# Time mix with the group mean taken out in the gathering products, the root by log and exp, and values spread by two single-pass products

## The chip, the cores and the metric

The kernel runs on one core of one Trainium2 chip. The metric is device time of one execution in microseconds (us), as the median of several runs. The profile is one more execution, recorded instruction by instruction. The engines are named as the profile names them: PE is TensorE (PEld its weight loads), DVE is VectorE, ACT is ScalarE, POOL is GpSimd and SP is SyncE, which issues most DMAs.

## What is computed

One layer of a perceiver model on 64 sequences of 32 tokens of 128 channels: x plus a cross attention, then x plus a time mix, then x plus a mixture of experts, each on a layer norm of x. The change touches the time mix alone. Cut to what matters there (16 heads of 8 channels, T = 32 steps):

```python
r, k, v, g = xr @ Wr, xk @ Wk, xv @ Wv, silu(xg @ Wg)
decay = exp(-exp(tdecay + tanh(xw @ td_w1) @ td_w2))
def step(S, inp):                                   # per head, S is 8 x 8
    kv = k_t[..., :, None] * v_t[..., None, :]
    y = einsum('bhi,bhij->bhj', r_t, S + u[None, :, :, None] * kv)
    return (d_t[..., None] * S + kv, y)
mu, var = yh.mean(-1), yh.var(-1)                   # over the 8 channels of a head
yn = (yh - mu) / sqrt(var + EPS) * ln_w + ln_b
return yn * g @ Wo
```

## The kernel before, in words

The program has three stages with a barrier between them: attention (to about 279 us of the profile), the time mix (to 478.6 us) and the experts. In the time mix channels lie on the 128 partitions and the 2048 tokens are worked in NB = 4 blocks of BLK = 512 columns. A block first mixes its input with the token before (`hidden`, five `mix` steps: PE product, DVE `mix_part`, POOL `mixed`), then makes six projections (`project`: decay1, r, k, v, decay2, g) that ACT takes out of PSUM. The 8 x 8 state of a head is worked as D = 8 passes j over full tiles: pass j holds the state's column j. In pass j (`state`) PE spreads value j of each head over the head's 8 channels, as a product of the mixed input with `v_weight` (columns of W_v copied out by POOL, L866); DVE multiplies by the key (`kv`, L1110) and runs a scan over time (`state`, L1115); POOL multiplies by the receptance (`read`, L893); PE sums over the head into bank Y with `to_column` (`y`, L1043, two passes later, LAG = 2). The current token's term is `bonus` (L1103).

After a block's last `y`, its group norm is worked while the next block runs: DVE adds Y and `bonus` (`sum`, L1123), PE averages over the head (`mean`, L1048), DVE subtracts (`y_cen`, L1130), ACT squares (L962), PE averages again (`variance`, L1052), ACT takes the root (L968), DVE takes the reciprocal in two halves (L1137) and multiplies (`norm`, L1142), ACT scales (L973), POOL gates (`gated`, L905), PE multiplies with W_o (`output`, L1057) and DVE adds to x (L1146). The last block has no next one, so its group norm runs alone at the stage's end.

Every engine walks the same hand-written list `order` and does its own part of each step, waiting on semaphores; each engine's instructions start in that order. Six products and eight state products share two PSUM banks in turn (`prod_no`): a product waits until the product two before it has been taken out. Beside this, the passes of the first 18 states carry other work: ACT casts a piece of the expert weights (L957) and POOL subtracts to get its low part (L899). Before the first block POOL prepares `to_column` (L863, L871), `v_weight` and zeroed tiles, while DVE makes the token differences `diff` (L1075) and `mixed_x` (L1080) that the first `hidden` product waits for.

Of the kernel before, what the change touches and what calls it, by code (L numbers as in the profile page):

```python
# [11 lines left out]
F32 = mybir.dt.float32  # L12
# [7 lines left out]
P = 128  # L20
C = 128
# [43 lines left out]
def perceiver_layer(nc, t, out):  # L65
# [4 lines left out]
    with ExitStack() as whole:  # L70
# [24 lines left out]
        same_head_mean = sb("same_head_mean", [P, P])  # L95

# [3 lines left out]
        mix_w2_last = sb("mix_w2_last", [TM, C])  # L100
# [97 lines left out]
        with ExitStack() as scope:  # L198
# [113 lines left out]
            def _(sp):  # L312
# [32 lines left out]
                sp.dma_start(mix_w2_last[:], mix_w2_rows[4 * TM:5 * TM, :]).then_inc(s_time_w_in, 16)  # L345
# [352 lines left out]
            def _(v):  # L698
# [6 lines left out]
                nc.vector.tensor_reduce(query_of[:], ident[:].rearrange("p (q n) -> p n q", n=N), AX.X, ALU.add)  # L705
                v.wait_ge(s_masks, 2)
# [57 lines left out]
        with ExitStack() as scope:  # L764
            def tile(name, shape):
# [5 lines left out]
            v_weight = tile("v_weight", [P, D, C])  # L771
            to_column = tile("to_column", [P, D, C])
            diff = tile("diff", [P, 2, BLK])
            mixed_x = tile("mixed_x", [P, BLK])
            mix_hidden = tile("mix_hidden", [P, BLK])
            mix_hidden_last = tile("mix_hidden_last", [TM, BLK])
            mix_part = tile("mix_part", [P, 2, BLK])
            mixed = tile("mixed", [P, 2, 5, BLK])
            decay_hidden = tile("decay_hidden", [TD, BLK])
# [3 lines left out]
            value = tile("value", [P, BLK])  # L783
# [7 lines left out]
            y_sum, y_cen, y_sq, y_std = [x_sq[:, TPB * k:TPB * k + TPB, :].rearrange("p t c -> p (t c)") for k in range(4)]  # L791
            y_norm, y_affine, y_gated, decay_exp = [x_cen[:, TPB * k:TPB * k + TPB, :].rearrange("p t c -> p (t c)")
                                                    for k in range(4)]
            y_rstd = y_std

            names = """s_params_turned s_params s_vweight s_tocolumn s_diff s_mixed_x s_hidden s_hidden_out
                s_mix s_mix_out s_mixed s_dhidden s_dexp s_decay s_decay_cut
                s_recep s_key s_value s_gate s_bonus_in s_bonus s_kv s_state s_read s_y s_y_sum
                s_mean s_y_cen s_y_sq s_var s_y_std s_y_rstd s_y_norm s_y_affine s_y_gated s_out
                s_x2 s_read_zero""".split()  # L800
            (s_params_turned, s_params, s_vweight, s_tocolumn, s_diff, s_mixed_x, s_hidden, s_hidden_out,
             s_mix, s_mix_out, s_mixed, s_dhidden, s_dexp, s_decay, s_decay_cut,
             s_recep, s_key, s_value, s_gate, s_bonus_in, s_bonus, s_kv, s_state, s_read, s_y, s_y_sum,
             s_mean, s_y_cen, s_y_sq, s_var, s_y_std, s_y_rstd, s_y_norm, s_y_affine, s_y_gated, s_out,
# [53 lines left out]
            def _(pool):  # L858
# [49 lines left out]
            def _(act):  # L908
# [7 lines left out]
                for s in order:  # L916
# [8 lines left out]
                    elif s[0] == "project":  # L925
# [13 lines left out]
                        elif s[2] == "v":  # L939
                            if n:  # L940
                                act.wait_ge(s_bonus, n)
# [820 lines left out]
```

## Time and profile before

| what | value |
|---|---|
| median of 3 runs | 674.94 us (674.17 to 675.16) |
| the profiled execution's own time | 677.61 us |
| its span, first to last instruction | 675.9 us |
| time mix, last layer norm block to last sum into x | about 281 to 478.6 us |
| busy in the whole span: PE, DVE, ACT, POOL | 80%, 63%, 49%, 55% |
| mean granted TensorE clock | 0.905 |

The profiled execution lies 2.67 us above the median. A busy engine of this profile may be waiting inside an instruction: the time printed for an instruction runs from its start to its end, also where it stood still for another engine. [...]

### The profile page before, as it was taken

How to read it: one execution, taken by the hardware profiler on the slowest of the kernel's cores; microseconds unless marked ns; L12 is line 12 of the kernel's file. 1: busy time of each engine (PE TensorE's matmuls, PEld its weight loads, DVE VectorE, ACT ScalarE, POOL GpSimd, SP SyncE). 2: the span in 40 equal slices, each digit the busy share in tenths (PEclk: the TensorE clock that was granted, in tenths of full speed). 3: DMA queues.
4: the chain of work that ended last, by engine and by line, in shares of the span. 5: the costliest groups of instructions: out<-in, count | busy, mean ns of one | idle time of the engine just before them, and what ended most of it. 6: DMA issues, size and time to landing. Idle time of an engine off the chain costs nothing. (4 is left out here: it accounts for less than half of the span.)

```text
span 675.9 us, 14702 instructions
## 1 busy us (share of the span) xinstructions
PE 538.1 (80%) x4426; PEld 355.7 (53%) x4426; DVE 424.6 (63%) x799; ACT 332.2 (49%) x1007; POOL 374.0 (55%) x721
## 2 busy tenths in 40 slices
PE   1889999999999999458887899874284677777792
PEld 1457777777777777322222232221263566766692
DVE  6257787778877787643857949596638133333346
ACT  2468888888888887123216142320252233333350
POOL 3126666666766665253694855633465656656540
PEclk9989999999999999756989989998567679999897
DMA  9014563222222220000000000000010111111116
GB/s 216 26 32 137 186 159 90 78 71 72 75 78 72 74 63 26 1 0 0 0 1 0 0 0 1 0 0 0 22 41 1 30 41 41 44 40 44 35 37 186
DMA packets 57640, 34.17 MB, mean 51 GB/s; under 512 B 4298, under 2 KB 56356, under 8 KB 57604
## 3 DMA queue, kind: packets, MB, share of 16 engines
q1 hardware_dynamic: 55108, 28.60, 15.0%
q0 software_dynamic: 2496, 5.12, 2.8%
q8 instruction: 19, 0.31, 0.2%
q14 instruction: 17, 0.14, 0.1%
HBM read 29.05 MB, written 4.65 MB: 50 GB/s over the span
## 5 line engine op out<-in xcount | busy, mean ns | idle before, releaser
L558 ACT ACTIVATE probs<-psum,neg_max 128x289 f32<-128x289 f32 x256 | 125.8, 498 | 34.7 <-DVE neg_max L726 34.7
L726 DVE TENSOR_REDUCE neg_max<-psum 128x1 f32<-128x289 f32 (+1 forms) x192 | 95.4, 552 | 44.8 <-PE psum L660 44.8
L610 PE MATMUL psum<-ident,probs 128*128 128x128 f32 x512 | 83.2, 286 | 1.6 <-ACT probs L558 1.3
L610 PEld LDWEIGHTS psum<-ident,probs 128*128 128x128 f32 x512 | 59.4, 152 | 26.8 <-issue 24.7
L893 POOL TENSOR_TENSOR read<-recep,state 128x496 f32<-128x496 f32 x32 | 44.6, 1396 | 39.6 <-DVE state L1115 39.6
L1380 POOL DMA_INDIRECT y_rows<-x_sq,dest_row x39 | 38.3, 983 | 40.3 <-DVE x_sq L1699 34.0
L456 POOL TENSOR_TENSOR inv_spread<-quad_of,inv_sum 128x128 f32<-128x128 f32 x64 | 25.5, 399 | 56.5 <-DVE inv_sum L722 56.5
L660 PE MATMUL psum<-kT,q_heads 32*128 32x289 f32 x512 | 49.8, 459 | 0.9 <-ACT probs L558 0.9
L558 ACT ACTIVATION_READ_ACCUMULATOR probs<-psum,neg_max 128x1 f32 x256 | 50.5, 197 | 0.0
L1586 PE MATMUL psum<-w_down,w_gate 128*128 (+1 forms) x234 | 36.3, 295 | 16.3 <-DVE x_sq L1699 16.3
L1115 DVE TENSOR_TENSOR_SCAN state<-decay,kv 128x512 f32<-128x512 f32 x32 | 48.1, 1502 | 1.1
L1373 POOL DMA_INDIRECT xs<-x_rows,source_row x39 | 37.8, 968 | 11.8 <-issue 9.0
L732 DVE COPY pT<-psum 128x512 f32<-128x512 f32 x64 | 43.6, 681 | 0.7 <-PE psum L610 0.7
L734 DVE COPY pT_own<-psum 97x512 f32<-97x512 f32 x64 | 43.6, 681 | 0.0
L1043 PE MATMUL psum<-read,to_column 128*128 128x512 f32 x64 | 35.7, 642 | 9.3 <-POOL read L893 9.2
L1586 PEld LDWEIGHTS psum<-w_down,w_gate 128*128 128x128 f32 (+1 forms) x234 | 31.9, 207 | 19.5 <-issue 19.4
L633 PE MATMUL psum<-pT,v_in 128*32 128x128 f32 x1024 | 41.2, 279 | 0.4 <-ACT o_rows L530 0.4
L1699 DVE COPY x_sq<-psum 128x128 f32<-128x128 f32 x39 | 11.4, 292 | 45.8 <-remote 27.1
L537 ACT COPY pT<-psum 128x512 f32<-128x512 f32 x64 | 39.4, 615 | 0.0
L617 PE MATMUL psum<-ident,probs 128*97 128x128 f32 x256 | 38.6, 274 | 0.0
L996 PE MATMUL psum<-mixed,v_weight 128*128 128x512 f32 x64 | 34.9, 627 | 4.0 <-ACT gate L953 3.3
L1692 DVE TENSOR_TENSOR ex_hidden<-w_up,psum 128x352 f32<-128x352 f32 x39 | 20.3, 521 | 26.4 <-PE psum L1562 10.6
(259 smaller groups left out, 1273.3 us busy)
## 6 DMA issues: line engine op xcount, KB each, us to landing
k_in<-in_ctx SPq DMA_DIRECT2D x64, 128.0 KB, 2.5
v_in<-in_ctx SPq DMA_DIRECT2D x64, 128.0 KB, 2.5
w_gate<-in_L_ffn_Wg SPq DMA_DIRECT2D x1, 1408.0 KB, 6.6
w_up<-in_L_ffn_Wu SPq DMA_DIRECT2D x1, 1408.0 KB, 6.8
x_res<-in_x SPq DMA_DIRECT2D x4, 256.0 KB, 3.6
v_own<-in_ctx SPq DMA_DIRECT2D x2, 512.0 KB, 8.0
w_down<-in_L_ffn_Wd SPq DMA_DIRECT2D x2, 512.0 KB, 5.4
x_rows<-x_cen SPq DMA_DIRECT2D x4, 256.0 KB, 2.3
```

What stands on the lines that cost most here:

```text
L537: nc.scalar.copy(pT[:, par, 0, :], bank[PT_BANK[0]]).then_inc(s_pT0_out, 1)
L558: last = nc.scalar.activation(probs_of(par, gr), bank[S_BANK[gr]][:, 0:KEYS], ACT.Exp, bias=neg_max[:, par, gr:gr + 1], accum_out=row_sum[ ...
L610: last = pe.transpose(bank[PT_BANK[h]][:, P * (2 * k + c):P * (2 * k + c) + P], probs_of(par, 2 * h + k)[:, P * c:P * c + P], ident[:])
L617: last = pe.transpose(OWN_BANK[0:OWN_ROWS, P * gr:P * gr + P], probs_own(par, gr), ident[:])
L633: pe.matmul(O_OUT[rows, :], v_in[:, u, c, rows], pT[:, par, gr // 2, P * (2 * (gr % 2) + c):P * (2 * (gr % 2) + c) + P], start=(c == 0), s ...
L660: last = pe.matmul(bank[S_BANK[gr]][:, 0:KEYS], q_heads[rows, par].rearrange("p h n -> p (h n)"), kT[rows, par, :], start=True, stop=True)
L726: nc.vector.tensor_reduce(neg_max[:, par, start:end], psum[:, start:end, 0:KEYS], AX.X, ALU.max, negate=True).then_inc(s_max, 1)
L732: nc.vector.tensor_copy(pT[:, 1 - par, 1, :], bank[PT_BANK[1]]).then_inc(s_pT1_out, 1)
L734: nc.vector.tensor_copy(pT_own[0:OWN_ROWS, 1 - par, :], OWN_BANK[0:OWN_ROWS, :]).then_inc(s_own_out, 1)
L893: g.tensor_tensor(read[:, q % (LAG + 1)].rearrange(SEQ, n=N)[:, :, 1:N], recep[:, par].rearrange(SEQ, n=N)[:, :, 1:N], state[:, q % (LAG + ...
L1115: nc.vector.tensor_tensor_scan(state[:, q % (LAG + 1)], decay[:, par], kv[:, q % 2], 0.0, ALU.mult, ALU.add).then_inc(s_state, 1)
L1586: last = pe.matmul(Y_BANK[:, 0:C], ex_hidden_T[0:size, i % 2, P * c:P * c + P], w_down[0:size, bass.ds(col + C * c, C)], start=(c == 0), s ...
```

## The change

The mean over a head is no longer subtracted in a step of its own. `to_column` holds -1/8 at all channels of a head and 1 - 1/8 at its own, so that the eight `y` products sum y minus its head mean in PSUM; the bonus term is added into the same bank by one more product with `centre` = identity minus mean (`add_bonus`, pass 4). What is left of the norm is: ACT copies Y and squares Y (`centre`), PE averages (`variance`), ACT takes log and then exp with scale -0.5 for the reciprocal root, DVE multiplies (`norm`). The DVE steps `sum` and `mean` and both reciprocals are gone, and so is the PE step `mean`. The later steps come in passes 0, 2, 3 and 5 of the next block instead of 0 to 7.

The values are projected once per block (`project v`, now first) and written by ACT twice: rounded to the single-pass type float32r (`value_high`) and exactly (`value`). POOL subtracts to `value_low` (also float32r). A state product is now two accumulated single-pass products with a 0/1 matrix `spread_value` in place of one float32 product. `v_weight` and its wait on the weights' DMAs are gone; POOL builds `spread_value`, `centre` and the full `to_column` before the first block. A new small mask `place_in_head` is made by DVE at the start of the program. Two small tiles move to other partitions.

```diff
+                nc.vector.tensor_reduce(place_in_head[:], ident[:].rearrange("p (h d) -> p d h", h=H), AX.X, ALU.add)
...
             for n in range(NB):
+                order.append(("project", n, "v"))
+                if n:
+                    order.append(("y", n - 1, D - 2))
                 order.append(("project", n, "decay1"))
                 if n:
-                    order.append(("y", n - 1, D - 2))
-                order.append(("project", n, "r"))
-                if n:
-                    order += [("y", n - 1, D - 1), ("sum", n - 1)]
-                order += [("project", n, k) for k in ("k", "v", "decay2", "g")]
+                    order += [("y", n - 1, D - 1), ("centre", n - 1)]
+                order += [("project", n, k) for k in ("r", "k", "decay2", "g")]
...
-                        order += [(name, n - 1) for name, when in (("mean", 0), ("variance", 1), ("inverse0", 2), ("inverse1", 3),
-                                                            ("norm", 4), ("gated", 5), ("output", 7))
+                        order += [(name, n - 1) for name, when in (("variance", 0), ("norm", 2), ("gated", 3), ("output", 5))
                                   if j == when]
                     if j == 1:
                         order.append(("bonus", n))
+                    if j == 4:
+                        order.append(("add_bonus", n))
...
-            order += [(name, NB - 1) for name in ("sum", "mean", "variance", "inverse0", "inverse1", "norm", "gated", "output")]
+            order += [(name, NB - 1) for name in ("centre", "variance", "norm", "gated", "output")]
...
-                g.memset(to_column[:], 0.0).then_inc(s_read_zero, 1)
-                pool.wait_ge(s_time_w_in, 16 * TIME_W_DMAS)
+                g.tensor_scalar(own_part[:], head_of[:], 1.0 - 1.0 / D, None, ALU.mult)
+                g.tensor_scalar(to_column[:], same_head_mean[:].unsqueeze(1).broadcast_to([P, D, C]), -1.0, None,
+                                ALU.mult).then_inc(s_read_zero, 1)
+                pool.wait_ge(s_read_zero, 1)
+                g.tensor_tensor(spread_value[:], same_head[:].unsqueeze(1).broadcast_to([P, D, C]),
+                                place_in_head[:].unsqueeze(2).broadcast_to([P, D, C]), ALU.mult).then_inc(s_spread_value, 1)
+                g.tensor_tensor(centre[:], ident[:], same_head_mean[:], ALU.subtract)
                 for j in range(D):
-                    last = g.tensor_copy(v_weight[:, j, :].rearrange("p (h i) -> p h i", h=H),
...
+                    last = g.tensor_copy(to_column[:, j, :].rearrange("p (h j) -> p h j", h=H)[:, :, j], own_part[:])
...
+                    elif s == ("project", n, "v"):
+                        pool.wait_ge(s_value, n + 1)
...
+                        g.tensor_tensor(value_low[:], value[:], value_high[:].bitcast(F32), ALU.subtract).then_inc(s_value_low, 1)
...
+                            nc.scalar.copy(value_high[:], source)
                             nc.scalar.copy(value[:], source).then_inc(s_value, 1)
...
+                    elif s[0] == "centre":
+                        act.wait_ge(s_y, D * n + D)
...
+                        nc.scalar.copy(y_cen[:], Y).then_inc(s_y_cen, 1)
...
+                        nc.scalar.activation(y_sq[:], Y, ACT.Square).then_inc(s_y_sq, 1)
...
-                        nc.scalar.activation(y_std[:], POST, ACT.Sqrt, bias=gn_eps[:]).then_inc(s_y_std, 1)
+                        nc.scalar.activation(y_rstd[:], POST, ACT.Ln, bias=gn_eps[:]).then_inc(s_y_log, 1)
+                        act.wait_ge(s_y_log, n + 1)
+                        nc.scalar.activation(y_rstd[:], y_rstd[:], ACT.Exp, scale=-0.5).then_inc(s_y_rstd, 1)
...
-                        product(s, v_weight[:, s[2], :], mixed[:, par, 2, :])
+                        pe.wait_ge(s_value_low, n + 1)
+                        bank_free(s)
+                        pe.matmul(prod_bank(s), spread_value[:, s[2], :], value_high[:], start=True, stop=False)
+                        pe.matmul(prod_bank(s), spread_value[:, s[2], :], value_low[:], start=False, stop=True).then_inc(s_prod, 1)
...
-                        pe.matmul(POST, same_head_mean[:], y_sum[:], start=True, stop=True).then_inc(s_mean, 1)
+                    elif s[0] == "add_bonus":
+                        pe.wait_ge(s_bonus, n + 1)
+                        pe.matmul(Y, centre[:], bonus[:, par], start=False, stop=False)
...
-                        nc.vector.reciprocal(y_rstd[:, part], y_std[:, part]).then_inc(s_y_rstd, 1)
```

## Rows read from the trace of the kernel before

**Rows 1.** The chain of work that ended last: its earliest piece (start us, us, what).

```profile
478.91 0.70 DVE ln_sum L138
```

**Rows 2.** Instructions grouped by line: busy us, mean ns | idle before, releaser.

```profile
L996 PE MATMUL psum<-mixed,v_weight 128*128 128x512 f32 x64 | 34.9, 627 | 4.0 <-ACT gate L953 3.3 <-ACT x_cen L944 0.7
L1137 DVE RECIPROCAL x_sq<-x_sq 128x256 f32<-128x256 f32 x8 | 13.7, 1726 | 2.6 <-ACT x_sq L968 2.6
```

**Rows 3.** Durations by line, ns: min/median/max, first and last start, form.

```profile
L893 POOL TENSOR_TENSOR read<-recep,state x32: 1232/1246/2167, 322.0 to 461.7; 128x496 f32<-128x496 f32 x32
L1115 DVE TENSOR_TENSOR_SCAN state<-decay,kv x32: 1224/1308/2117, 320.7 to 459.1; 128x512 f32<-128x512 f32 x32
L881 POOL TENSOR_TENSOR mixed<-mix_part,ln_T x20: 1255/1264/2190, 305.3 to 432.3; 128x512 f32<-128x512 f32 x20
```

**Rows 4.** Timeline, block 1: start us, us, engine, line, operation, out and in.

```profile
369.23 1.72 DVE L1137 RECIPROCAL x_sq<-x_sq 128x256 f32<-128x256 f32 x1
369.39 1.25 POOL L893 TENSOR_TENSOR read<-recep,state 128x496 f32<-128x496 f32 x1 [3.08 <-DVE state L1115]
...
379.06 0.93 POOL L899 TENSOR_TENSOR up_low<-w_up,up_high 128x352 fp32r<-128x352 f32 x1
...
379.28 1.80 DVE L1115 TENSOR_TENSOR_SCAN state<-decay,kv 128x512 f32<-128x512 f32 x1
```

**Rows 5.** Stretches: us, busy PE PEld DVE ACT POOL, granted clock, DMA.

```profile
333.30:351.64 18.34, 16.32 (x29) 4.25 (x28) 11.74 (x13) 0.59 (x1) 18.26 (x14) 0.91 0.00 1
...
372.75:393.01 20.26, 17.01 (x35) 5.52 (x34) 16.00 (x17) 2.55 (x5) 18.92 (x15) 0.87 0.00 0
...
414.42:432.38 17.96, 15.90 (x37) 4.99 (x35) 15.60 (x16) 1.40 (x2) 14.59 (x11) 1.00 0.00 0
...
449.91:462.92 13.01, 7.21 (x20) 2.84 (x20) 11.31 (x12) 0.81 (x1) 9.56 (x6) 1.00 0.00 0
```

**Rows 6.** Stretches again, from a block's last read to the next block's first kv.

```profile
351.64:358.51 6.87, 6.06 (x13) 2.34 (x14) 1.45 (x3) 4.96 (x7) 2.24 (x4) 1.00 0.00 1
...
393.01:400.53 7.52, 7.52 (x16) 2.89 (x15) 1.44 (x2) 3.67 (x6) 2.24 (x4) 0.90 0.00 0
...
432.38:438.39 6.01, 5.87 (x13) 2.33 (x14) 1.44 (x2) 3.67 (x6) 1.35 (x2) 1.00 0.00 0
```

**Rows 7.** Timeline, projections of block 1: product decay2, table load; and an Exp.

```profile
354.53 1.12 PE L996 MATMUL psum<-decay_hidden,decay_w 64*128 64x512 f32 x2
...
355.24 1.28 ACT L944 ACT_TABLE_LOAD   x1
...
437.15 0.63 ACT L949 ACTIVATE decay<-x_cen 128x512 f32<-128x512 f32 x1
```

**Rows 8.** Timeline, experts' stage: single-pass products of 352 columns, one after another.

```profile
563.42 0.32 PE L1562 MATMUL psum<-gate_high,xs_low 128*128 x1
563.58 0.32 PE L1560 MATMUL psum<-up_high,xs_high 128*128 x1
```

**Rows 9.** Timeline, before block 0: POOL's copies and DVE's differences.

```profile
295.12 2.94 POOL L866 COPY v_weight<-w_time 128x128 f32<-128x128 f32 x8
...
295.55 0.68 DVE L1075 TENSOR_TENSOR diff<-ln_T 128x496 f32<-128x496 f32 x1 [1.90 <-ACT params L914]
...
296.45 0.75 DVE L1080 SCALAR_TENSOR_TENSOR mixed_x<-diff,params,ln_T 128x512 f32<-128x512 f32 x1
```

**Rows 10.** Timeline, start of the program: a mask made by DVE.

```profile
3.24 0.37 DVE L705 TENSOR_REDUCE query_of<-ident 128x32 f32<-128x128 f32 x1
```

**Rows 11.** Timeline, group norm of the last block.

```profile
464.20 0.69 DVE L1123 TENSOR_TENSOR x_sq<-psum,bonus 128x512 f32<-128x512 f32 x1 [2.60 <-PE psum L1043]
...
468.68 0.69 ACT L968 ACTIVATE x_sq<-psum,gn_eps 128x512 f32<-128x512 f32 x1 [1.22 <-PE psum L1052]
469.40 3.37 DVE L1137 RECIPROCAL x_sq<-x_sq 128x256 f32<-128x256 f32 x2 [2.60 <-ACT x_sq L968]
472.80 0.69 DVE L1142 TENSOR_TENSOR x_cen<-x_sq 128x512 f32<-128x512 f32 x1
```

More of the change, by code:

```diff
@@ L95, in perceiver_layer @@
         same_head_mean = sb("same_head_mean", [P, P])
+        place_in_head = sb("place_in_head", [P, D])
         mix_w1 = sb("mix_w1", [P, 5 * TM])
         mix_w2 = sb("mix_w2", [P, C])
-        mix_w2_last = sb("mix_w2_last", [TM, C])
+        mix_w2_last = sb("mix_w2_last", [TD + TM, C])[TD:TD + TM, :]
         decay_w1 = sb("decay_w1", [P, TD])
@@ L770, in perceiver_layer @@
             gn_eps = tile("gn_eps", [P, 1])
-            v_weight = tile("v_weight", [P, D, C])
+            spread_value = scope.enter_context(nc.sbuf_tensor("spread_value", [P, D, C], F32R))
+            value_high = scope.enter_context(nc.sbuf_tensor("value_high", [P, BLK], F32R))
+            value_low = scope.enter_context(nc.sbuf_tensor("value_low", [P, BLK], F32R))
             to_column = tile("to_column", [P, D, C])
+            own_part = tile("own_part", [P, H])
+            centre = tile("centre", [P, C])
             diff = tile("diff", [P, 2, BLK])
@@ L941, in _ @@
                                 act.wait_ge(s_bonus, n)
+                                act.wait_ge(s_value_low, n)
+                                act.wait_ge(s_prod, prod_no[("state", n - 1, D - 1)] + 1)
+                            nc.scalar.copy(value_high[:], source)
                             nc.scalar.copy(value[:], source).then_inc(s_value, 1)
@@ L989, in _, with bank_free @@
                 by_no = {no: key_ for key_, no in prod_no.items()}
-                def product(key_, lhsT, rhs, rows=P):
+                def bank_free(key_):
                     no = prod_no[key_]
@@ L995, in product @@
                         pe.wait_ge(*freed_by(by_no[no - 2]))
+                def product(key_, lhsT, rhs, rows=P):
+                    bank_free(key_)
                     pe.matmul(prod_bank(key_)[0:rows, :], lhsT, rhs, start=True, stop=True).then_inc(s_prod, 1)
@@ L1024, in _ @@
                             pe.wait_ge(s_dhidden, n + 1)
-                            product(("decay2", n), decay_w2[:], decay_hidden[:])
+                            product(("decay2", n), decay_w2[:], decay_hidden)
                         else:
@@ L1116, in _ @@
                                                      ALU.mult, ALU.add).then_inc(s_state, 1)
-                    elif s[0] == "sum":
-                        v.wait_ge(s_y, D * n + D)
-                        v.wait_ge(s_bonus, n + 1)
-                        if n:
-                            v.wait_ge(s_y_cen, n)
-                            v.wait_ge(s_mean, n)
-                        nc.vector.tensor_tensor(y_sum[:], Y, bonus[:, par], ALU.add).then_inc(s_y_sum, 1)
-                    elif s[0] == "mean":
-                        v.wait_ge(s_mean, n + 1)
-                        v.wait_ge(s_y_sum, n + 1)
-                        if n:
-                            v.wait_ge(s_y_norm, n)
-                            v.wait_ge(s_y_sq, n)
-                        nc.vector.tensor_tensor(y_cen[:], y_sum[:], POST, ALU.subtract).then_inc(s_y_cen, 1)
-                    elif s[0] in ("inverse0", "inverse1"):
-                        half = int(s[0][-1])
-                        part = slice(BLK // 2 * half, BLK // 2 * (half + 1))
-                        v.wait_ge(s_y_std, n + 1)
-                        if n:
-                            v.wait_ge(s_y_norm, n)
-                        nc.vector.reciprocal(y_rstd[:, part], y_std[:, part]).then_inc(s_y_rstd, 1)
                     elif s[0] == "norm":
-                        v.wait_ge(s_y_rstd, 2 * n + 2)
+                        v.wait_ge(s_y_cen, n + 1)
+                        v.wait_ge(s_y_rstd, n + 1)
                         if n:
```

55 lines of the change are left out of this document (23 added, 32 removed).

## The prediction, made before the changed kernel ran

> **What bounds the kernel now.** I read the chain of work that ended last first. Its earliest piece starts at 478.91 us, behind the time mix [rows 1]; the chain says nothing about the stage that is changed, but it says that what follows is a chain of its own that starts with the stage's last sum, so a shorter time mix is passed on whole. For the stage itself I went to the timeline, block by block, and then to the durations.
>
> By the timeline DVE looks like the limit: in the passes of blocks 1 and 2 it hardly idles, and the reciprocals that go cost 13.7 us, eight of 1.73 [rows 2]. The reader should not stop there. A scan takes 1.22 us at best and up to 2.12; `read` 1.23 to 2.17, `mixed` 1.26 to 2.19 [rows 3]. The long ones are waits inside an instruction: a scan that starts at 379.28 while POOL's `up_low` runs until 379.99 takes 1.80, that is, it begins in truth when POOL ends [rows 4]. A reciprocal beside a `read` leaves it at 1.25 [rows 4]. So DVE operations with two inputs in SBUF (scan, `norm`, `diff`, `mixed_x`) and POOL's operations shut each other out, while those that read PSUM or one input don't.
>
> With that I add up the exclusive work between the end of a block's scan 3 and the end of its last `read` [rows 5]. Block 1: five reads at 1.246, four low parts at 0.93 [rows 4], four `mixed` and `gated` at 1.26, four scans at 1.224, `norm` at 0.69 [rows 11]: 21.8 us, in a stretch of 20.3. Block 2 has no low parts left there: 18.1 in 18.0. Block 3 has neither low parts nor `mixed`: 13.1 in 13.0. (A little over 100%, as neighbours overlap by their starts.) Block 0 shows POOL busy 18.26 of 18.34. **The late passes of all blocks are bound by what DVE and POOL exclude each other from, and the reciprocals are no part of that.**
>
> **The change part by part.** The sum is made against the profiled execution, 677.61 us, and carried to the median, which lies 2.67 lower.
>
> *Start.* `place_in_head` is one more DVE reduce like `query_of`, 0.37 [rows 10], ahead of the first layer norm: +0.35 (0 to 0.37, if the norm waits for its data anyway).
>
> *POOL's preparation.* Eight copies of 0.37 on the mean (2.94 in all) go [rows 9]. In their place, and in that of a memset, come a fill of `to_column` from SBUF, 1024 columns, and `spread_value`, 1024 columns from two inputs. At the rate of `read` (1.246 for 496) the second takes 2.5 us; the first at most 2.9, the copies' rate, and perhaps half of it for one start in place of eight. As the memset ahead of the copies falls away, they run from somewhat before 295.12 to about 299, just where DVE makes `diff` (295.55), one short operation more, and `mixed_x`, done at 297.20, for which the first `hidden` product waits and nothing covers [rows 9]. Short copies let these slip through; passes of 2 us don't. `diff` waits for the fill, the next for `spread_value`, and `mixed_x` ends near 300.4: +3.2 (0 if DVE slips through, 3.7 at most).
>
> *Projections.* A state product was two passes of a float32 product, 627 ns each on the mean [rows 2], about 1.1 us together; single-pass products follow one another every 0.16 us for 352 columns [rows 8], so 0.23 for 512, and 0.65 for both with a drain of 0.16 to 0.2 (0.32 is printed for one). In the passes that hides behind the exclusive work; before pass 0 it is on the path: -0.45. ACT's wait for the last `y` (`centre`) now stands ahead of r, k, decay2 and g in ACT's queue: behind it are the copies that free the banks, so PE waits too. The new chain from the last `read`: `y` 1.25, copy and square 1.2, r's copy 0.6, decay2 1.2 with its start [rows 7], Exp 0.75, state product 0.65: 5.65. Today it takes 6.87 (a table load of 1.28 among it [rows 7], which stays), 7.52 (at clock 0.90) and 6.01 [rows 6]. I take -0.6, -1.0 and -0.4, and -0.5 in block 0, where v and r pass in another order: -2.5 (0 to -4). POOL's `value_low` (1.26) is queued behind the last low part and `mixed`; it ends 3.5 us after `read`, and the state product needs it at 5.0: nothing, and one for one beyond those 1.5.
>
> *Passes.* DVE loses 2 x 1.73 + 0.67 in the passes of blocks 1 to 3 and 0.69 ahead of them. Only what stands before scan 3 counts: the first reciprocal lies between scan 2 and kv 3. In block 1 kv 3 then waits for its product, held by `hidden`, and the low part of pass 2 falls behind scan 3: +0.3. Block 2: 0.6 earlier, and `norm` (0.69) leaves the full stretch: -1.4. Block 3, with no `hidden`: 1.7 and 0.7: -2.4. Block 0 has no group norm beside it, but loses the gap in which POOL stood idle: +0.4. `add_bonus` takes the place of the PE step `mean`, one product each. Sum -3.1 (0 to -6).
>
> *Last group norm.* Today it is 8.6 us from the sum's start to `norm` [rows 11]. After: copy and square 1.2, `variance` 1.15, log 0.69 (as the root [rows 11]), exp 0.63 [rows 7], hand-overs 0.25, and a table load between log and exp, 1.28: 5.2. -3.5. No Ln is in this trace. A load is shown to start as soon as ACT is free, during the product it waits for (355.24, while decay2 runs to 355.65 [rows 7]), so a load ahead of the log is hidden; one ahead of the exp is not. Bounds: -4.8 with no load, -2.2 with both open. I take one, because Exp behind another function paid one in [rows 7].
>
> [...]
>
> *Clock.* PE does less: 32 state products at half the passes. The stretches of blocks 0 and 1 already show 0.91 and 0.87; block 3, with PE busy 7.21 of 13.01, shows 1.00 [rows 5]. The lower level in one projection phase cost about 1.5 (7.52 against 6.01 [rows 6]). I take one more such phase and 0.5 in the last `y` and `variance`: +2.0 (0 to +10).
>
> Sum: 0.35 + 3.2 - 2.5 - 3.1 - 3.5 + 2.0 = -3.55. Profiled 674.1, median **671.4**.
>
> **The rivals.**
> *DVE is the bound after all.* For it: DVE busy 16.00 of 20.26 and 15.60 of 17.96 [rows 5], nearly no idle around. Then each of the three blocks gains its 4.1 us in the passes, 12.4 in place of 3.1: 662.1. Against it: the sums above, which fill the stretches without the reciprocals.
>
> *The clock, slower.* Place: the three projection phases, a chain of products and ACT copies with no cover. At the lower level y, r, k, decay2 and the state product take double, some 3.5 us a phase beyond what ACT hides: 10.5 in place of 2.0: 679.9. It decides from the point where two of the three phases fall. For it: the drops to 0.91 and 0.87 come late in the passes, as PE waits on POOL, and PE will wait more. Against it: block 3's 1.00.
>
> *One table for log and exp.* Then the load between them is not made: 671.4 - 1.28 = 670.1.
>
> *The preparation finds room.* If DVE's differences slip through, -3.2: 668.2.
>
> **How the numbers follow.** Forecast as summed 0.50 (its own range 667.5 to 674.5), DVE bound 0.13, clock 0.17, one table 0.12, room in the preparation 0.08. The measurement tells about 0.2% (1.35 us) from no change. Faster holds most of the forecast (0.36), DVE, table and preparation (0.31 together): 0.67. Same: 0.11 of the forecast and a third of the clock: 0.17. Slower: the rest, 0.16. The range leaves out most of the DVE case and the worse half of the clock's: 665.0 to 678.5.
>
> **What would show it.** Right: from scan 3's end to the last `read` the four stretches keep their lengths within 1 us, but for `norm`'s 0.7 in blocks 2 and 3; scans still print up to 2.1; `mixed_x` ends 2.8 to 3.7 later after its `diff` could start; an ACT_TABLE_LOAD lies between log and exp in the last block, whose `norm` starts 5.2 after the last `y`; state products print 0.3 to 0.4 per pass. Wrong: passes shorter by 4 us a block (DVE), a granted clock of 0.50 across projections (clock), `value_low` ending after the Exp, which would put POOL on the projections' path, or a fill of `to_column` far longer than `read`'s rate.

## The result and the profile after

The changed kernel takes 663.69 us (median of ten executions, 659.41 to 668.87) against 674.56 for the kernel before beside it (672.25 to 676.11): ratio 0.984, 95% interval 0.980 to 0.988. A second comparison gave 661.05 against 672.75, ratio 0.981 (0.977 to 0.985). The forecast was 671.4: the direction was right, the gain of some 11 us was three times the 3.6 forecast, and the time lies below the range of 665.0 to 678.5. The profiled execution of the changed kernel took 661.77 us with a span of 660.1; it lies 1.9 under its median where the one before lay 2.67 over its own, so the two traces differ by 15.8 us, some 5 more than the medians.

Where these 15.8 us lie, stage by stage, from the same points in both traces (us; the forecast's terms beside them):

| stretch | before | after | change | forecast |
|---|---|---|---|---|
| start of the program to the first `diff` | 295.55 | 296.10 | +0.55 | +0.35 |
| `diff` to block 0's first `kv` | 24.38 | 22.56 | -1.82 | +2.7 (preparation +3.2, projection -0.5) |
| last `read` to the next block's first `kv`, three times | 20.40 | 17.83 | -2.57 | -2.0 |
| first `kv` to last `read`, four blocks | 122.59 | 116.43 | -6.16 | -3.1 |
| last `read` to the last `norm` | 9.88 | 6.39 | -3.49 | -3.5 |
| last `norm` to the end | 203.10 | 200.79 | -2.31 | 0 |
| clock, a term of its own | | | | +2.0 |

The rest of the chain starts earlier by as much as the time mix shortens, as with [rows 1]; this row of the chain of work of the changed kernel stands where that one stood:

```profile
465.42 0.70 DVE ln_sum L139
```

The stretches from the end of a block's scan 3 to the end of its last `read`, for the changed kernel (us, busy PE, PEld, DVE, ACT, POOL, granted clock, DMA); they answer to [rows 5]:

```profile
331.15:350.05 18.90, 15.94 (x32) 5.19 (x31) 12.48 (x13) 1.65 (x4) 18.90 (x15) 0.91 0.00 1
371.21:390.80 19.59, 16.93 (x40) 6.33 (x40) 13.34 (x15) 1.76 (x4) 19.51 (x15) 0.91 0.00 0
409.70:425.90 16.20, 15.87 (x42) 6.25 (x41) 12.94 (x15) 1.37 (x3) 16.20 (x12) 1.00 0.00 1
441.31:452.92 11.61, 7.68 (x25) 3.41 (x23) 9.91 (x10) 0.00 (x0) 9.20 (x6) 1.00 0.01 1
```

The reader should go to the POOL column. In blocks 0 to 2 POOL now prints work in every part of the stretch (19.51 of 19.59, 16.20 of 16.20). Before it did so in block 0 alone: 18.26 of 18.34, then 18.92 of 20.26, 14.59 of 17.96 and 9.56 of 13.01 [rows 5]. The gaps were there to be read, and the change closed most of them. How POOL fills block 2, from the timeline (start us, us, engine, line, operation):

```profile
410.02 1.24 POOL L903 TENSOR_TENSOR read<-recep,state 128x496 f32<-128x496 f32 x1
411.23 1.26 POOL L915 TENSOR_TENSOR x_cen<-x_cen,gate 128x512 f32<-128x512 f32 x1
412.45 2.18 POOL L886 TENSOR_TENSOR mixed<-mix_part,ln_T 128x512 f32<-128x512 f32 x1
```

A `mixed` of 1.26 prints 2.18: 0.92 of it is the wait for a scan, less than the scan's own 1.22. The pattern of `mixed` and `read` repeats to the end of the stretch. Five reads, four `mixed`, one `gated` and four waits of 0.92 make 6.23 + 5.04 + 1.26 + 3.68 = 16.21: the 16.20 of the stretch.

The projections, last `read` to first `kv` (same columns); they answer to [rows 6]:

```profile
350.05:356.51 6.46, 5.74 (x14) 2.32 (x14) 0.75 (x1) 5.54 (x9) 3.46 (x4) 1.00 0.00 0
390.80:396.49 5.69, 5.66 (x14) 2.32 (x14) 0.76 (x2) 4.26 (x8) 3.46 (x4) 1.00 0.00 0
425.90:431.58 5.68, 5.51 (x13) 2.32 (x14) 0.75 (x1) 3.96 (x8) 2.57 (x3) 1.00 0.00 0
```

The preparation, from the timeline; it answers to [rows 9]:

```profile
295.24 2.77 POOL L869 TENSOR_SCALAR to_column<-same_head_mean 128x1024 f32<-128x1024 f32 x1
296.10 0.71 DVE L1099 TENSOR_TENSOR diff<-ln_T 128x496 f32<-128x496 f32 x1 [1.90 <-ACT params L924]
296.73 0.17 DVE L1100 TENSOR_SCALAR diff<-ln_T 128x16 f32<-128x16 f32 x1
296.93 0.75 DVE L1104 SCALAR_TENSOR_TENSOR mixed_x<-diff,params,ln_T 128x512 f32<-128x512 f32 x1
298.09 1.89 POOL L872 TENSOR_TENSOR spread_value<-same_head,place_in_head 128x1024 fp32r<-128x1024 f32 x1
```

DVE's three operations run at their usual lengths beside the fill, and `spread_value` comes after them. The last group norm, ScalarE and the `norm` behind it; it answers to [rows 11]:

```profile
455.30 1.28 ACT L984 ACT_TABLE_LOAD   x1
456.59 0.69 ACT L984 ACTIVATE x_sq<-psum,gn_eps 128x512 f32<-128x512 f32 x1
457.30 1.28 ACT L986 ACT_TABLE_LOAD   x1
458.59 0.63 ACT L986 ACTIVATE x_sq<-x_sq 128x512 f32<-128x512 f32 x1
459.31 0.69 DVE L1146 TENSOR_TENSOR x_cen<-x_sq 128x512 f32<-128x512 f32 x1 [7.71 <-ACT x_sq L986]
```

Two table loads: the one ahead of the log lies beside the variance product, the one ahead of the exp is open, as forecast.

### The profile page after: what moved, and what is told of

Same layout as the page of the kernel before. It is cut to its first block and busy times, and to the rows that moved or that the text cites. A ratio compares the mean times of both kernels' runs of the same rounds, so it can differ in the third digit from the quotient of the medians.

```text
span 660.1 us, 14684 instructions
## 1 busy us (share of the span) xinstructions
PE 523.7 (79%) x4426; PEld 355.9 (54%) x4426; DVE 407.9 (62%) x784; ACT 342.8 (52%) x1022; POOL 383.2 (58%) x720
## 5 line engine op out<-in xcount | busy, mean ns | idle before, releaser
L1377 POOL DMA_INDIRECT xs<-x_rows,source_row x39 | 37.8, 968 | 11.8 <-issue 9.3
L886 POOL TENSOR_TENSOR mixed<-mix_part,ln_T 128x512 f32<-128x512 f32 x20 | 32.7, 1637 | 4.1 <-DVE mix_part L1113 4.1
```

## The experiments

Theory E is the prediction's (the late passes are bound by POOL's operations and the DVE scans that shut each other out), D says that DVE's time is the bound, P that PE's queue is. Each time is compared with the kernel before on the same chip; the changed kernel's own ratio is 0.981 to 0.984.

**The changed kernel again** (no edit).

> The changed kernel once more, beside the three below on the same chip. Two theories of why its gain of 10.9 us in the medians is larger than the 3.6 forecast: (clock) part of it is a granted clock that happens to be higher, so that the changed kernel's runs spread over some 8 us and the long ones show a lower granted clock (659.4 at 0.909, 667.6 at 0.886 in the comparison); (work) the spread is small against the gain and every run stays below the kernel before. Expected by the first: a ratio anywhere from 0.977 to 0.992 with a low clock in the long runs; by the second: 0.984 with a spread of some 3 us.

661.05 us, 657.48 to 665.12, ratio 0.981 (0.977 to 0.985). The work theory holds for the gain (every execution lies below every one of the kernel before), the clock theory for the spread. Its profiled execution shows where a slower one loses: projections of block 2,

```profile
390.66:398.58 7.92, 7.89 (x16) 2.76 (x16) 0.76 (x2) 4.27 (x8) 3.46 (x4) 0.84 0.00 0
```

the same stretch of the program that took 5.69 at clock 1.00 in the other trace. The stretch from `diff` to block 0's first `kv` tells the same. Kernel before, changed kernel, changed kernel again:

```profile
295.55:319.93 24.38, 20.27 (x28) 5.60 (x28) 5.94 (x10) 5.33 (x9) 9.99 (x21) 0.58 0.00 0
```

```profile
296.10:318.66 22.56, 18.40 (x28) 5.04 (x28) 5.87 (x9) 5.54 (x10) 12.93 (x18) 0.67 0.00 0
```

```profile
294.68:318.65 23.97, 19.80 (x28) 5.38 (x28) 5.88 (x9) 5.54 (x10) 12.96 (x18) 0.58 0.00 0
```

At the same clock, 0.58, the change gains 0.41 there, not 1.82; the rest was the clock's. So the table above is one execution: this second trace gains -0.4, -0.3, -5.3 and -2.6 in the four kinds of stretches between `diff` and the last `norm`, 8.7 us in all, the first 14.0. The medians' 11 to 12 lie between.

**Root and reciprocals back in the changed kernel**, behind scans 1 and 2.

```diff
-  nc.scalar.activation(y_rstd[:], POST, ACT.Ln, bias=gn_eps[:])
-  nc.scalar.activation(y_rstd[:], y_rstd[:], ACT.Exp, scale=-0.5)
+  nc.scalar.activation(y_rstd[:], POST, ACT.Sqrt, bias=gn_eps[:])
...
+  elif s[0] in ("inverse0", "inverse1"):
+      nc.vector.reciprocal(y_rstd[:, part], y_rstd[:, part])
```

> The changed kernel with Sqrt on ScalarE and two reciprocals on VectorE in place of the log and exp; everything else as changed. The reciprocals come after scan 1 and scan 2, ahead of norm. Price in the last group norm by the rows: 2 x 1.73 in place of a table load of 1.28 and an exp of 0.63, +1.55. Theory E (the prediction's: the late passes are bound by what VectorE and GpSimd exclude each other from): a reciprocal costs only ahead of scan 3, hidden in block 1, +1.5 in block 2, +2.5 in block 3: +5.5 against the changed kernel. Theory D (VectorE is the bound throughout): +3.46 in each of blocks 1 to 3, +12. Theory P (TensorE's queue sets the passes, as its instructions in block 2 of the changed kernel follow each other every 3.4 us per pass): VectorE has room, +1.6.

678.32 us, ratio 1.006 (1.003 to 1.009): 17 us more than the changed kernel, beyond every theory. The timeline of block 2 shows what none of them had priced:

```profile
410.74 1.73 DVE L1143 RECIPROCAL x_sq<-x_sq 128x256 f32<-128x256 f32 x1
412.56 0.69 DVE L1149 TENSOR_TENSOR x_cen<-x_sq 128x512 f32<-128x512 f32 x1
413.28 0.81 ACT L989 ACTIVATE x_cen<-x_cen,params 128x512 f32<-128x512 f32 x1 [10.36 <-DVE x_cen L1149]
414.11 1.28 ACT L933 ACT_TABLE_LOAD   x1
415.41 0.60 ACT L933 ACTIVATE mix_hidden<-psum 128x512 f32<-128x512 f32 x1
416.65 1.21 PE L1038 MATMUL psum<-mix_hidden,mix_w 32*128 32x512 f32 x1 [5.98 <-ACT small_hidden L934]
```

`norm` comes behind both reciprocals; ScalarE's affine step waits for it for 10.36 us and stands ahead of the Tanh of `hidden` in ScalarE's queue, which then loads another table; PE waits 5.98 us for `mix_hidden`. So this was no clean measure of the reciprocals, and I repeated it with the steps where the kernel before has them.

**The same with the passes of the kernel before.**

```diff
-  ("inverse0", 1), ("inverse1", 2), ("norm", 2), ("gated", 3), ("output", 5)
+  ("inverse0", 2), ("inverse1", 3), ("norm", 4), ("gated", 5), ("output", 7)
```

> As undo_log (Sqrt and two reciprocals in the changed kernel), but norm, gated and output stand in the passes of the kernel before (reciprocals after scans 2 and 3, norm after scan 4, output after scan 7), so that ScalarE's affine step, which waits for norm, no longer stands ahead of the Tanh of hidden in its queue. Theory Q (most of undo_log's 17 us came from that queue: norm late by 5.7 us, Tanh and all mix products behind it): the loss shrinks to the mirror of log_alone, 0.4 in block 1, 1.5 in block 2, 2.1 in block 3, 1.5 in the last group norm: +5.5 against the changed kernel. Theory D (VectorE's time itself): +12 or more, as in undo_log.

672.55 us, ratio 0.999 (0.996 to 1.003): some 11 over the changed kernel, 6 less than with the early places. The late stretches of blocks 1 to 3, and the projections of blocks 2 and 3:

```profile
367.70:387.98 20.28, 15.91 (x34) 6.38 (x33) 16.01 (x17) 2.38 (x5) 18.95 (x15) 0.82 0.00 0
411.00:428.97 17.97, 16.43 (x36) 6.75 (x37) 15.72 (x16) 0.81 (x1) 14.62 (x11) 0.80 0.00 0
448.43:461.43 13.00, 6.86 (x22) 2.85 (x21) 11.31 (x11) 0.81 (x1) 9.56 (x6) 1.00 0.00 0
...
387.98:396.59 8.61, 8.58 (x17) 2.61 (x16) 0.75 (x1) 4.91 (x10) 3.46 (x5) 0.83 0.00 0
428.97:438.01 9.04, 9.01 (x18) 2.95 (x17) 0.75 (x1) 5.33 (x10) 2.61 (x3) 0.84 0.00 0
```

These are the stretches of the kernel before, to 0.02 us: 20.26, 17.96, 13.01 [rows 5]. So in these late stretches the whole difference is the reciprocals with the later places of `norm` and what follows it; the value products and the centring are no part of it. In blocks 1 to 3 they cost 0.7, 1.8 and 1.4 us there, and POOL has its gaps back (14.62 of 17.97). The first `kv` to the last `read` is longer than in the changed kernel by 0.8, 0.2, 3.0 and 2.1, the last group norm by 1.4. Block 0 has no group norm beside it, so its 0.8 is not the reciprocals'; the others make 6.7. Against the second trace of the changed kernel, whose clock in the early passes of block 2 was 0.88 as here and not 1.00, they make 5.0 (0.4, 2.0, 2.1 and 0.5). That brackets Q's 5.5 and is far from D's 12. The other part of the 11 us stands in the projections: 8.61 and 9.04 at clock 0.83 and 0.84 for 5.69 and 5.68 at 1.00. All twelve executions of this kernel have a mean granted clock of 0.885 to 0.896, the changed kernel's 0.886 to 0.910. The kernel before has 0.904 to 0.920 beside it with the same reciprocals, so they alone don't lower it; what does stays open.

**Log and exp alone in the kernel before.**

```diff
-  nc.scalar.activation(y_std[:], POST, ACT.Sqrt, bias=gn_eps[:])
+  nc.scalar.activation(y_std[:], POST, ACT.Ln, bias=gn_eps[:])
+  nc.scalar.activation(y_rstd[:], y_std[:], ACT.Exp, scale=-0.5)
...
-  nc.vector.reciprocal(y_rstd[:, part], y_std[:, part])
```

> The kernel before with only the log and exp in place of the root and the two reciprocals; mean, centring and float32 value products as before. Theory E: -1.55 in the last group norm, -1.7 in block 3 (a reciprocal stands ahead of scan 3), -0.6 in block 2: -4 against the kernel before. Theory D: -1.55 and 3.46 in each of blocks 1 to 3, -12. Theory P: -1.6, as VectorE had room.

670.86 us, ratio 0.9965 (0.994 to 0.9995). By the trace the whole is near E's: first `kv` to last `read` 34.15, 30.33 and 22.43 in blocks 1 to 3, that is -0.35, -1.5 and -2.1 where E had 0, -0.6 and -1.7, and from the root to `norm` 2.66 in place of 4.12, -1.46. The places are not E's. It had all of the passes' share ahead of scan 3; but with only the reciprocals gone from DVE, the late stretches of blocks 1 to 3 are 20.05, 16.96 and 11.95 for 20.26, 17.96 and 13.01 [rows 5]. Blocks 2 and 3:

```profile
412.27:429.23 16.96, 15.95 (x38) 5.33 (x36) 14.40 (x15) 1.40 (x2) 14.56 (x11) 1.00 0.00 0
445.73:457.68 11.95, 8.21 (x23) 3.10 (x21) 10.26 (x10) 0.81 (x1) 9.56 (x6) 0.97 0.00 0
```

In block 3 two rows show how. The kernel before has a reciprocal ahead of the next `kv` and scan, and POOL's `read` waits for that scan; with log alone it waits 1.05 us less:

```profile
449.83 1.73 DVE L1137 RECIPROCAL x_sq<-x_sq 128x256 f32<-128x256 f32 x1
453.44 1.61 POOL L893 TENSOR_TENSOR read<-recep,state 128x496 f32<-128x496 f32 x1 [2.21 <-DVE state L1115]
```

```profile
448.20 1.61 POOL L893 TENSOR_TENSOR read<-recep,state 128x496 f32<-128x496 f32 x1 [1.16 <-DVE state L1117]
```

The 5.4 us don't all arrive: the projection of block 2 took 8.67 here at a granted clock of 0.89, where the kernel before took 7.52 at 0.90 [rows 6].

**One float32 value product in the changed kernel.**

```diff
-  pe.matmul(prod_bank(s), spread_value[:, s[2], :], value_high[:], start=True, stop=False)
-  pe.matmul(prod_bank(s), spread_value[:, s[2], :], value_low[:], start=False, stop=True)
+  product(s, spread_value[:, s[2], :], value[:])
```

> The changed kernel with one float32 product of the unsplit value per state pass in place of the two single-pass products; no high and low part of the value is made. Theory E: the product is on the path only before pass 0 of each block, 4 x 0.45 = +1.8, less what the split's own copy on ScalarE gives back (0.6 in front of the first pass, mostly hidden): +1 to +2. Theory P: a pass takes 0.45 us longer in each of the 7 passes of the four blocks: +8 to +14. Theory D: as E.

663.25 us, ratio 0.987 (0.983 to 0.992), +2.2 in the medians. The projection of block 3 (block 2's took 6.09 too) and the late stretch of block 2:

```profile
428.66:434.75 6.09, 6.05 (x14) 2.33 (x14) 0.75 (x1) 4.66 (x8) 1.36 (x3) 1.00 0.00 0
```

```profile
412.36:428.66 16.30, 16.30 (x40) 6.01 (x40) 13.41 (x14) 0.59 (x1) 15.07 (x11) 1.00 0.00 1
```

0.4 a projection, as forecast (0.45), and nothing to speak of in the late stretches: 16.30 and 11.61 for 16.20 and 11.61 in blocks 2 and 3, with each state product some 0.4 us longer (1.13 from start to end in block 2 for 0.73). P falls. Ahead of scan 3 the longer product does show: from the first `kv` to the last `read` blocks 0 to 3 take 0.4, 0.3, 1.7 and 0.0 us more than in the changed kernel's first trace, 0.4, 0.5, 0.7 and 0.0 more than in its second.

**Idle work on DVE, and on POOL**, behind the scan, or behind the read, of the passes 3 to 6 of every block of the changed kernel.

```diff
+  if 3 <= s[2] <= 6:
+      nc.vector.reciprocal(idle_out[:], ln_T[:, 0:96])
```

```diff
+  if 3 <= s[2] <= 6:
+      g.tensor_tensor(idle_out[:], ln_T[:, 0:272], ln_T[:, 272:544], ALU.mult)
```

> The changed kernel with one idle reciprocal of 128x96 (one input in SBUF, by the rows of 128x256 about 0.65 us) on VectorE behind the scans of passes 3 to 6 of every block, 16 in all, 10.4 us of VectorE time. Theory E (late passes bound by what VectorE's scans and GpSimd exclude each other from, VectorE with slack): blocks 0 to 2 keep their lengths within 0.5 us, block 3 at most +1.2: 0 to +3 in all. Theory D (VectorE is the bound): +8 to +10.

> The changed kernel with one idle product of 128x272 (two inputs in SBUF, at read's rate about 0.68 us) on GpSimd behind the reads of passes 3 to 6 of every block, 16 in all, 10.9 us of GpSimd time. Theory E: GpSimd is busy without a gap in the late passes of blocks 0 to 2, so 2.7 us come on top in each of them, and 1 to 2.7 in block 3: +9 to +11. Theory D: GpSimd has room behind VectorE, 0 to +3.

DVE's 16 operations of 0.723 us are 11.6 us of work; the kernel took 663.93 us (ratio 0.985, 0.982 to 0.989). POOL's 16 of 0.757 (the median; those that wait for a scan print more) are 12.1; that kernel took 674.39 (ratio 1.002, 0.9997 to 1.0045). Blocks 2 and 3 with idle work on DVE:

```profile
408.67:425.46 16.79, 15.87 (x42) 6.26 (x41) 15.65 (x19) 1.67 (x3) 14.47 (x12) 1.00 0.00 0
440.87:453.48 12.61, 7.69 (x25) 3.41 (x23) 11.16 (x14) 0.00 (x0) 8.37 (x6) 0.99 0.00 1
```

and on POOL:

```profile
414.91:433.73 18.82, 16.72 (x40) 6.30 (x40) 13.77 (x15) 1.07 (x2) 18.74 (x15) 0.91 0.00 0
449.15:463.06 13.91, 7.92 (x25) 3.33 (x23) 9.87 (x10) 0.00 (x0) 13.83 (x10) 1.00 0.01 1
```

With DVE's work the four blocks grow by 0.1, 0.0, 0.6 and 1.0 us between first `kv` and last `read`, with POOL's by 2.8, 3.6, 3.7 and 2.3. E is confirmed, D falls. DVE has room, but not without end: in blocks 2 and 3 a fifth and a third of the idle work show.

**Table loads by hand** in the changed kernel.

```diff
+  def table(no):
+      nc.scalar.add_instruction(mybir.InstLoadActFuncSet(
+          act_func_set_id=no, name=nc.get_next_instruction_name(), engine=mybir.EngineType.Activation))
...
   nc.scalar.activation(decay[:, par], decay_exp[:], ACT.Exp, scale=-1.0).then_inc(s_decay, 1)
+  table(18)
...
   nc.scalar.activation(gate[:, par], source, ACT.Silu).then_inc(s_gate, 1)
+  if n:
+      table(6)
```

By the kernel's text number 18 goes in ahead of Silu and number 6 ahead of log and exp; number 0 goes in the same way ahead of `hidden`'s Tanh from block 1 on. What each one served stands in the trace below.

> The changed kernel with ScalarE's table loads placed by hand: one table with both log and exp ahead of each log, the table of exp and tanh ahead of hidden's Tanh, Silu's table right behind decay2's second Exp. Theory T (the load of 1.28 us between log and exp comes from the automatic placing alone): no load between them, norm 3.9 us behind the last y in place of 5.2, and no load ahead of decay2's Exp in block 1 (0.8 us on the path of that projection): -2.1 us, ratio to the kernel before 0.98. Theory U (the load between them is needed or hidden elsewhere): the same time as the changed kernel. [...]

659.76 us, ratio 0.979 (0.976 to 0.983); the interval overlaps the changed kernel's, so by the time alone the 2 us can't be told. The trace shows T at both places, the last group norm,

```profile
454.01 0.69 ACT L998 ACTIVATE x_sq<-psum,gn_eps 128x512 f32<-128x512 f32 x1 [1.22 <-PE psum L1092]
454.73 0.63 ACT L1000 ACTIVATE x_sq<-x_sq 128x512 f32<-128x512 f32 x1
```

with `norm` 5.02 us behind the last `read` for 6.39, and the projection of block 1, 5.69 for 6.46. Which functions one load served, from ScalarE's timeline of this run, between the projections of block 1 and those of block 2 (L925 is the edit's load):

```profile
352.12 0.63 ACT L973 ACTIVATE decay<-x_cen 128x512 f32<-128x512 f32 x1
352.77 1.28 ACT L925 ACT_TABLE_LOAD   x1
354.06 0.60 ACT L978 ACTIVATE gate<-psum 128x512 f32<-128x512 f32 x1
354.68 1.28 ACT L925 ACT_TABLE_LOAD   x1
...
356.36 0.68 ACT L998 ACTIVATE x_sq<-psum,gn_eps 128x512 f32<-128x512 f32 x1
357.07 0.63 ACT L1000 ACTIVATE x_sq<-x_sq 128x512 f32<-128x512 f32 x1
...
365.23 1.28 ACT L925 ACT_TABLE_LOAD   x1
366.53 0.60 ACT L944 ACTIVATE mix_hidden<-psum 128x512 f32<-128x512 f32 x1
...
385.54 0.59 ACT L951 ACTIVATE small_hidden<-psum 64x512 f32<-64x512 f32 x1 [0.79 <-PE psum L1034]
...
391.12 0.69 ACT L968 ACTIVATE x_cen<-psum,params 128x512 f32<-128x512 f32 x1 [0.54 <-PE psum L1034]
391.84 0.64 ACT L973 ACTIVATE decay<-x_cen 128x512 f32<-128x512 f32 x1
392.49 1.28 ACT L925 ACT_TABLE_LOAD   x1
```

Behind `table(18)` at 352.77 comes the Silu (L978); behind `table(6)` at 354.68 the log (L998) and the exp (L1000), 0.71 us from start to start; behind `table(0)` at 365.23 the Tanhs (L944, L951) and both Exps (L968, L973), with no other load until 392.49. The time mix has 11 loads in this trace, all at L925, where the changed kernel's has 13. The changed kernel's own loads, four of 1283 ns ahead of the log and four ahead of the exp, come from how they were placed: here no load lies between log and exp in any of the four blocks.

**GpSimd's low parts out of the passes** of the changed kernel.

```diff
-  if 1 <= q <= len(splits):
-      g.tensor_tensor(low, exact, high.bitcast(F32), ALU.subtract)
+  if q == D * NB - 1:
+      low_parts(range(3 * (NB - 1), len(splits) - 1))
...
   g.tensor_tensor(value_low[:], value[:], value_high[:].bitcast(F32), ALU.subtract)
+  if n:
+      low_parts(range(3 * n - 3, 3 * n))
```

> The changed kernel with GpSimd's 18 low parts of the experts' weights (0.93 us each, two 0.55) taken out of the passes: three each behind value_low in the projections of blocks 1 to 3, where GpSimd idles 3 us, eight behind the last read, where it idles 8 us, one behind the last gated. Theory E (the late passes are bound by GpSimd's operations and the scans that wait for them): blocks 0 and 1 lose 3 to 4 low parts each behind scan 3, so their stretches fall from 18.9 and 19.6 to about 16, and early passes lose 0 to 1 a block: -6 to -9 against the changed kernel, ratio to the kernel before about 0.971. Theory P (TensorE's queue sets these passes, busy 15.9 of 18.9 and 16.9 of 19.6): the stretches cannot fall below TensorE's own 16 to 17, -4 at most. Both fall if a low part in a projection delays the decay cut or the first read.

651.46 us, ratio 0.970 (0.967 to 0.973), 10 to 12 under the changed kernel by the medians (8 to 10 by the ratios) and 20 under the kernel before. Late stretches of blocks 0 to 2:

```profile
328.29:343.18 14.89, 13.92 (x32) 4.89 (x31) 12.31 (x13) 2.24 (x5) 14.81 (x10) 1.00 0.01 2
363.05:379.02 15.97, 14.89 (x40) 5.96 (x40) 14.21 (x15) 2.30 (x5) 15.89 (x11) 1.00 0.00 1
396.96:414.63 17.67, 17.56 (x42) 6.79 (x41) 13.65 (x15) 1.15 (x3) 13.39 (x11) 0.90 0.00 0
```

Blocks 0 and 1 lose 4.0 and 3.6, as E says. Block 2, which had no low part there, is 1.5 longer at clock 0.90: now PE is busy 17.56 of 17.67 and POOL 13.39. That PE is the next bound is read from these shares; no run tests it.

> hand_tables and low_moved together. If the two gains lie in different places (tables: last group norm and block 1's projection; low parts: late passes of blocks 0 and 1) they add: -2.1 and -6 to -9 against the changed kernel, ratio to the kernel before about 0.967.

652.25 us, ratio 0.969 (0.967 to 0.972): no better than the low parts alone. The tables' gain is in its trace (`norm` 5.02 behind the last `read`, projections of 5.69 to 5.70), but late stretches of 17.91 and 18.26 in blocks 1 and 2 with the clock at 0.90 and 0.91 take it back in that execution. Whether 2 us are there on the mean stays open.

**The preparation.** `spread_value` ahead of the fill; then the fill in its place, but started together with `diff`.

```diff
+  g.tensor_tensor(spread_value[:], same_head[:].unsqueeze(1).broadcast_to([P, D, C]),
+                  place_in_head[:].unsqueeze(2).broadcast_to([P, D, C]), ALU.mult).then_inc(s_spread_value, 1)
   g.tensor_scalar(to_column[:], same_head_mean[:].unsqueeze(1).broadcast_to([P, D, C]), -1.0, None,
                   ALU.mult).then_inc(s_read_zero, 1)
```

```diff
+  pool.wait_ge(s_params, 1)
   g.tensor_scalar(to_column[:], same_head_mean[:].unsqueeze(1).broadcast_to([P, D, C]), -1.0, None,
                   ALU.mult).then_inc(s_read_zero, 1)
```

> The changed kernel with GpSimd's spread_value (two inputs, 1.89 us) made ahead of to_column's fill (one input, 2.77 us), so that the first stands beside VectorE's diff, diff0 and mixed_x. Theory X (the preparation cost nothing because a GpSimd operation with one input does not shut VectorE's two-input operations out, while one with two does): diff waits for spread_value, mixed_x ends 0.8 to 1.5 us later behind diff's possible start than the 1.58 of the changed kernel, and the stage starts that much later. Theory Y (VectorE slips through whatever GpSimd does): diff to mixed_x's end stays 1.6 us. By the time neither can be told from the other: at most +1.5, 0.2%.

> The changed kernel with one wait more: GpSimd's fill of to_column (one input, 2.77 us) waits for the same parameters as VectorE's diff, so that both start together in place of the fill 0.86 us ahead. Theory N (a one-input operation of GpSimd never shuts VectorE's two-input operations out): diff 0.71, diff 0.17 and mixed_x 0.75 as in the changed kernel, 1.6 us in all. Theory B (it does so in its beginning alone, which in the changed kernel lay ahead of diff; diff0's 1.01 in spread_first was that): 0.8 to 1.0 more, 2.5 us in all. Theory W (it does so throughout, and the changed kernel was luck): mixed_x ends 4 us or more behind the start of diff. The time of the whole differs by less than one look can tell.

663.92 us (ratio 0.984, 0.979 to 0.988) and, in a single execution, 665.01: as expected, the time tells nothing. The timelines do; `spread_value` first:

```profile
294.32 1.89 POOL L869 TENSOR_TENSOR spread_value<-same_head,place_in_head 128x1024 fp32r<-128x1024 f32 x1
295.27 1.48 DVE L1099 TENSOR_TENSOR diff<-ln_T 128x496 f32<-128x496 f32 x1 [1.90 <-ACT params L924]
296.67 1.01 DVE L1100 TENSOR_SCALAR diff<-ln_T 128x16 f32<-128x16 f32 x1
297.72 0.75 DVE L1104 SCALAR_TENSOR_TENSOR mixed_x<-diff,params,ln_T 128x512 f32<-128x512 f32 x1
```

and the fill with `diff`:

```profile
295.00 0.67 DVE L1100 TENSOR_TENSOR diff<-ln_T 128x496 f32<-128x496 f32 x1 [1.90 <-ACT params L925]
295.05 3.25 POOL L870 TENSOR_SCALAR to_column<-same_head_mean 128x1024 f32<-128x1024 f32 x1 [0.97 <-ACT params L925]
295.60 1.01 DVE L1101 TENSOR_SCALAR diff<-ln_T 128x16 f32<-128x16 f32 x1
296.64 0.75 DVE L1105 SCALAR_TENSOR_TENSOR mixed_x<-diff,params,ln_T 128x512 f32<-128x512 f32 x1
```

Beside `spread_value`, `diff` takes 1.48 for 0.71: it waits for it. Beside the fill, DVE is held up once, right after the fill could begin (1.01 for 0.17), and `mixed_x`, also with two inputs, then runs in 0.75 while the fill goes on for more than a microsecond. `diff` to the end of `mixed_x` is 3.20 and 2.39 in place of 1.58. X holds for `spread_value`, B for the fill: it shuts DVE out in about its first 0.9 us only. Why only there, no run shows.

## Why the prediction was right or wrong

*What bounds the late passes: right for the changed kernel, but the sum was wrong.* POOL's operations and the scans bind its late passes (idle work on POOL costs its full price, on DVE next to none; low parts taken out give it back). The failed step is "The late passes of all blocks are bound by what DVE and POOL exclude each other from, and the reciprocals are no part of that". It rested on sums that met the stretches (18.1 in 18.0, 13.1 in 13.0) with scans at 1.224. In the changed kernel POOL waits only 0.92 for one; with that, block 2 before has 16.2 and 0.69 for `norm`, 16.9, and 1.1 us are left over. They belong to the second reciprocal, which sat behind scan 3: the run with log alone takes 16.96 there, and over blocks 1 to 3 its late stretches are 2.3 us shorter, which the sum had put at nothing. POOL's 14.59 of 17.96 [rows 5] was the hint, and I had read POOL's share for block 0 alone; but it hints at more than the reciprocals, for POOL still idles 2.4 us of the 16.96.

A second term was put at nothing too: "In the passes that hides behind the exclusive work", said of the shorter state products. The run with the float32 product shows them to be worth some 1.5 us in the passes against the changed kernel's second trace, whose clock is the nearer one (0.4, 0.5 and 0.7 in blocks 0 to 2). Measured, the passes gave -6.2, not -3.1 (block 0 -0.3 for +0.4, block 1 -0.2 for +0.3, block 2 -2.4 for -1.4, block 3 -3.2 for -2.4), and -5.3 in the second trace. The two terms make somewhat more than the difference; how they share it no run separates.

*DVE is the bound after all, 662.1.* The measured time lies next to this rival, and it is wrong all the same: it wanted 12.4 us in the passes, where 6.2 came, and 11.6 us of idle work on DVE cost the passes 1.7.

*Preparation: wrong.* "`diff` waits for the fill, the next for `spread_value`" didn't happen; +3.2 was 0. The fill's short hold on DVE was over when `diff` could start, 0.86 us behind the fill; started together, they cost 0.8 us (2.39 for 1.58), so the room is one of timing, and DVE does not slip through beside the fill's start. The fill itself takes so long (2.77) that `spread_value` comes after `mixed_x`. The rival with room in the preparation (0.08) had the time right at this place, by luck as to the cause.

*Projections: right.* The chain of 5.65 came out at 5.69 and 5.68, and with its table load at 6.46 in block 1 (6.27 forecast); the value products' share of 0.45 measured 0.4. `value_low` was in time. Of block 2's -1.83 a part is the clock of the trace before (0.90 [rows 6]).

*Last group norm: right* to 0.1 us in the first trace, with the load placed as forecast (its own terms, 8.6 less 5.2, make 3.4, not 3.5). In the second trace it gave 2.6, at a clock of 0.64 from the last `read` to `norm`. The rival of one table, a supposition when it was written, didn't come in this kernel; the run with loads by hand shows that it can be had, 1.37 there.

*Clock: the size was near, the place in the sum was not.* A projection with the clock at 0.84 costs 2.2 more (7.92 for 5.69) where 1.5 was taken, and the last `y` and `variance` 0.85 (7.24 for 6.39) where 0.5 was, but both fall in some executions and not in others, and the kernel before has such stretches too (0.90 in block 2 [rows 6]). That products take double at the lower level holds at 0.50: the last `variance` prints 2.07 in the second trace, its clock at 0.50, and 1.12 in the first at 1.00. Over a whole projection of blocks 1 to 3 it stood at 0.84 or more in both traces. The changed kernel's median holds no visible +2.0. The start's +0.35 can't be seen either: the first `diff` came at 296.10 and 294.68 in two executions of the same kernel.

Together: 3.2 for the preparation, 3.0 in the passes and 2.0 of clock, all unpaid, turn -3.55 into -11.8; the medians show -10.9 and -11.7. That the two meet so closely is partly luck, as the 3.0 is from one trace and would be 2.2 from the other.

## What to carry to other kernels

Where two engines exclude each other, read the busy column of both in every stretch before trusting a sum of durations: a sum that meets the stretch with full durations can count overlaps twice, and a gap on the engine that should be full shows a wait that the sum lacks. An engine that is not the limit still sets the time at the place where the limiting one waits for it: two reciprocals of 3.5 us a block cost 0.4 to 2.1 us at the places of the kernel before, and 3.9 to 7.5 at the earlier ones, where ScalarE's queue stood behind them. And work that only has to be done some time should leave the stage whose engine is full: moving the low parts gave nearly as much as the whole change.

## What the runs showed of the hardware

Not expected: POOL's fill with one broadcast input (128x1024 in 2.77 us) was slower than `spread_value` with two (1.89), and it held DVE up only at its start (1.01 for 0.17), while two-input `mixed_x` ran in 0.75 beside the rest of it; beside `spread_value` the two-input `diff` took 1.48 for 0.71. The prediction's word on operations that read PSUM holds for `kv`: its 32 print 0.624 to 0.692 in the trace of the kernel before. But one-input operations of DVE are not free of POOL, as the prediction had it from the reciprocal beside a `read`: the operation held up by the fill has one input (1.01 for 0.17), and in block 0 of the kernel before the same operation prints 1.22 beside a `read`. The program behind the time mix's last sum, the same in all these kernels but for a table load, took 191.6 to 197.3 us over the fourteen traces, so two single profiles can differ by 5 us where nothing was changed.
